# A two-layer vision kernel: new positions for the expert work, the lane sum and the step size inside the scan passes

## The chip, the cores and the metric

The kernel runs on one core of a Trainium2 chip. The metric is the device time of one execution in microseconds (us). The kernel before takes 6230.1 us, the median of three runs (6223.33 to 6236.14). Engines are named as the profile names them: PE (TensorE, with PEld its weight loads), DVE (VectorE), ACT (ScalarE), POOL (GpSimd) and SP (SyncE, which issues the DMAs).

## The reference

Four images of 384 channels by 32 x 32 positions go through two layers. Cut to what matters here:

```
# layer 0: selective scan in four directions, then a low-rank feed-forward net
x = x + L0_conv(ln(x))         # 4 directions x 384 channels x 16 states x 1024 positions
t = t + L0_ffn(ln(t))
# layer 1: selective scan in one direction on 768 channels, then a mixture of experts
x = x + L1_conv(ln(x))         # 1 direction x 768 channels x 16 states x 1024 positions
t = t + L1_ffn(ln(t))          # 4 experts, h = gelu(x w1 + b1), y = h w2 + b2, weighted by the gate

def scan_step(h, inp):         # the selective scan of both layers
    dtt, ut, bt, ct = inp
    h = h * exp(dtt * A) + (dtt * ut) * bt
    y = sum_over_states(h * ct)
```

Here dt = softplus(low-rank product + bias), and B, C and the low-rank part are one projection of the input.

## The kernel before

All images are done on one core, one after the other. The scans are done state by state with the position along the free axis: one scan instruction runs 512 positions (a half of an image) of 128 channels for one of the 16 states. The function `fused_scans` holds this. It is called seven times, and in six of the calls it carries guests: a part of the expert work of an earlier image, which fills engines that the scans leave free.

- Three **image passes** scan layer 0 in four directions. Each has 24 **lanes** (a lane is one direction, one half and one tile of 128 channels), a lane has 16 **steps** (one state each), so 384 steps. They carry 72 pairs of expert units.
- Four **mamba passes** scan layer 1: 12 lanes, 192 steps. The first carries nothing, the other three carry 24 pairs each.

Lanes come in groups, three to a group in an image pass and six in a mamba pass. A group is one half. Groups of the first half must keep the last state of every scan (DVE at L1064, ACT at L941); groups of the second half start from it.

Each engine runs its own program over the same step numbers and waits for the others by semaphores, in strict order. In step s (state n of its lane):

- ACT writes the decay exp(delta A) of the step into a PSUM bank (`decay`, L949).
- POOL multiplies du by B (`drive`, L1013).
- DVE scans (L1059), and in 11 of 16 steps multiplies by C (`weigh`, L1072); in the other five (n = 1, 4, 7, 10, 13) POOL multiplies (L1022).
- PE adds the product of the state into bank 0 by a transposing matmul against the identity (`add`, L851, 4 matmuls).

Four PSUM banks rotate over **places** (L681): the steps, and between them the projection, the step size ("delta") of the next lane, and the sum of the lane before. Whoever takes a place waits until the place four before it is vacated (`vacated`, L699). So ACT's decays are at most four places ahead of DVE; in a first half, where ACT also copies the last state of the product three steps back (`keep`, L939), three.

Around this, per lane:

- The sum of the lane before: ACT copies bank 0 (`copy_sum`, L951, at step COPY_AT), PE turns it back (`back`, L855, at BACK_AT, in the place before SUM_AT), DVE adds it to the output (`take`, L1074, at TAKE_AT). PE's first add of a lane waits for the copy (L847).
- The delta of the next lane: PE's `dt_product` (L830) four steps before `delta_at`, ACT's Abs, Exp and Ln (L925 to L937) and DVE's `delta` (L1040) one step after it. With DELTA_AT = 10 that is step 11. The decay four places after the delta's place, step 13, waits for DVE's delta.
- Before a new group, PE projects at step 0 (`project`, L820, 3 or 6 matmuls of 512 columns), ACT takes it at step 5 (L923).

The guests come in pairs of units of 128 hidden channels by 256 positions: PE `up` (L872, 3 matmuls a unit), ACT `gelu` (L962: a table load, two Gelus, and a load back to the Exp and Ln table at L993), PE `down` (L885, 3 matmuls a unit), and after six pairs DVE `evict` (L1088) and, two steps on, `accumulate` (L1094). After four experts SP stores the finished quarter and, in an image pass, reloads it from the next image (`exchange`, L760). Their steps come from a table, `pattern`: in an image pass ((1, 8, 9), (6, 13, 14), (11, 18, 20)) gives the steps of up, gelu and down of the three pairs of a lane (a number over 15 lies in the next lane), in a mamba pass ((1, 8, 11), (9, 16, 19)) those of two pairs. The units of a pair go up, and down, in two successive steps each. The last pair of an image pass goes down in steps 388 and 389 and its evict is at step 392, after the last scan (383); in a mamba pass the evict is at step 199, after 191.

## Time and profile before

| | |
|---|---|
| median of three runs | 6230.1 us |
| profiled execution, its own time | 6236.14 us |
| its span | 6234.3 us |
| busy: PE, DVE, POOL, ACT | 78%, 78%, 66%, 55% |
| image passes | 1350 to 2169, 2848 to 3667, 4340 to 5157 us |
| mamba passes | 856 to 1234, 2324 to 2724, 3822 to 4223, 5314 to 5715 us |
| image pass: scans of DVE, first to last | 1360.38 to 2150.60 us (790 us, 384 steps) |

Busy times are shares of the whole span. What one step costs is read inside a pass, from the instruction that makes DVE wait. The last expert work, for the fourth image, comes after the passes (from about 5800 us) and is PE's alone.

### The profile page before, as it was taken

The page shows a single profiled execution, that of the slowest core. Times are in us where ns is not written, and L with a number is a line of the kernel's source. Part 1 is how long each engine was busy: PE and PEld are TensorE (multiplying, and loading weights), DVE is VectorE, ACT ScalarE, POOL GpSimd, SP SyncE. Part 2 cuts the span into 40 slices and gives each one's busy share as a digit, 9 for nine tenths or more (in the row PEclk, how much of TensorE's full clock was granted, in tenths as well). Part 3 has the DMA queues.
Part 4 walks back from the last instruction along what each step waited for, and adds up shares of the span by engine and source line. Part 5 has one row for each costly group of instructions (what it writes and reads, how often), then busy time and mean ns, then how long its engine had stood idle before and what let it go on. Part 6 is the DMA issues. An engine that isn't in the chain of part 4 may idle for free. (4 is left out here: it accounts for less than half of the span.)

```text
span 6234.3 us, 68415 instructions
## 1 busy us (share of the span) xinstructions
PE 4887.2 (78%) x20704; PEld 3415.4 (55%) x20704; DVE 4834.7 (78%) x5344; ACT 3398.2 (55%) x5222; POOL 4083.9 (66%) x3001
## 2 busy tenths in 40 slices
PE   6777776668888877777888877776888887777999
PEld 2222244446666646545666645563666664565777
DVE  7999769848888758956988866994888885796544
ACT  4433434337777646635777754662777764564222
POOL 6999538828888618835888843890888881785211
PEclk8898875589999988887999988888999998888999
DMA  5555224327776506625776723651676760562110
GB/s 196 213 210 208 79 104 165 118 105 238 244 249 242 183 29 224 212 76 183 243 257 229 260 98 119 212 178 55 240 259 231 262 211 24 200 214 97 54 46 33
DMA packets 339330, 1059.64 MB, mean 170 GB/s; under 512 B 31330, under 2 KB 121442, under 8 KB 333832
## 3 DMA queue, kind: packets, MB, share of 16 engines
q1 hardware_dynamic: 338952, 1055.17, 48.7%
q8 instruction: 167, 2.74, 0.2%
q14 instruction: 211, 1.73, 0.1%
HBM read 1046.13 MB, written 8.91 MB: 169 GB/s over the span
## 5 line engine op out<-in xcount | busy, mean ns | idle before, releaser
L851 PE MATMUL banks<-ident,prod 128*128 128x128 f32 x5280 | 938.0, 309 | 675.1 <-DVE prod L1072 479.9
L851 PEld LDWEIGHTS banks<-ident,prod 128*128 128x128 f32 x5280 | 683.5, 156 | 1014.0 <-DVE prod L1072 812.4
L1013 POOL TENSOR_TENSOR h<-half_du_a,Bb 128x512 f32<-128x512 f32 x768 | 965.5, 1276 | 65.1 <-DMA Bb<-half_rows 38.4
L949 ACT ACTIVATE banks<-half_delta_a,A 128x512 f32<-128x512 f32 x1152 | 770.4, 686 | 432.9 <-DVE half_delta_a L1040 203.8
L1059 DVE TENSOR_TENSOR_SCAN banks<-banks,h 128x512 f32<-128x512 f32 x660 | 807.5, 1223 | 163.9 <-ACT banks L949 92.8
L1072 DVE TENSOR_TENSOR prod<-banks,half_C_a 128x512 f32<-128x512 f32 x792 | 547.7, 692 | 112.5 <-DMA half_C_a<-half_rows 17.2
L1022 POOL TENSOR_TENSOR h<-h,half_C_a 128x512 f32<-128x512 f32 x360 | 462.3, 1284 | 259.2 <-DVE half_carry_a L1064 188.5
L885 PE MATMUL banks<-Cb,w_a 128*128 128x256 f32 x2304 | 552.4, 380 | 2.3 <-ACT Cb L962 2.3
L1059 DVE TENSOR_TENSOR_SCAN banks<-banks,half_carry_a,h 128x512 f32<-128x512 f32 x396 | 506.1, 1278 | 52.6 <-ACT banks L949 38.3
L872 PE MATMUL banks<-big,w_a 128*128 128x256 f32 x1728 | 469.2, 417 | 85.3 <-ACT Cb L962 83.3
L403 PE MATMUL banks<-prod,ident 128*128 128x512 f32 x648 | 384.5, 735 | 186.3 <-DVE prod L545 141.0
L1013 POOL TENSOR_TENSOR h<-half_du_a,Cb 128x512 f32<-128x512 f32 x384 | 484.5, 1275 | 40.1 <-DVE banks L1059 31.2
L1013 POOL TENSOR_TENSOR h<-half_du_b,Bb 128x512 f32<-128x512 f32 x384 | 482.9, 1277 | 33.1 <-DMA Bb<-half_rows 20.0
L949 ACT ACTIVATE banks<-half_delta_b,A 128x512 f32<-128x512 f32 x576 | 385.2, 686 | 215.1 <-DVE half_delta_b L1040 101.9
L872 PEld LDWEIGHTS banks<-big,w_a 128*128 128x128 f32 x1728 | 339.2, 208 | 189.5 <-ACT Cb L962 93.8
L885 PEld LDWEIGHTS banks<-Cb,w_a 128*128 128x128 f32 x2304 | 411.8, 190 | 45.5 <-ACT Cb L962 3.2
L461 ACT ACTIVATE banks<-delta_first,A 128x1024 f32<-128x1024 f32 x192 | 214.6, 1118 | 382.8 <-DVE prod L545 318.8
L851 PE MATMUL banks<-ident,h 128*128 128x128 f32 x2400 | 408.8, 299 | 0.0
L962 ACT ACT_TABLE_LOAD x288 | 369.5, 1283 | 5.1
L993 ACT ACT_TABLE_LOAD x288 | 369.5, 1283 | 5.0
L1059 DVE TENSOR_TENSOR_SCAN h<-banks,h 128x512 f32<-128x512 f32 x300 | 365.2, 1217 | 7.5 <-POOL h L1013 3.8
L403 PEld LDWEIGHTS banks<-prod,ident 128*128 128x128 f32 x648 | 133.3, 224 | 430.7 <-DVE prod L545 255.2
(328 smaller groups left out, 10830.8 us busy)
## 6 DMA issues: line engine op xcount, KB each, us to landing
Bb<-half_rows SPq DMA_DIRECT2D x640, 512.0 KB, 4.2
Cb<-half_rows SPq DMA_DIRECT2D x320, 512.0 KB, 4.5
w_a<-w_in SPq DMA_DIRECT2D x256, 576.0 KB, 5.6
half_C_a<-half_rows SPq DMA_DIRECT2D x160, 512.0 KB, 7.4
w_b<-w_in SPq DMA_DIRECT2D x128, 576.0 KB, 5.7
Bb<-rows SPq DMA_DIRECT2D x96, 512.0 KB, 4.1
Cb<-rows SPq DMA_DIRECT2D x96, 512.0 KB, 3.8
half_C_b<-half_rows SPq DMA_DIRECT2D x80, 512.0 KB, 7.4
```

Of the source, the lines that this page charges most:

```text
L403: mm = eng.matmul(ps[:, c, :], m.ident[:, :], src[:, cols(c)], start=n == 0, stop=added(s) == (i + 1) * N, skip_group_check=True)
L461: eng.activation(slot(s), m.delta[:, i % 2, :], ACT.Exp, scale=lanes[i].A[:, a:a + 1]).then_inc(st.decay, 1)
L851: mm = eng.matmul(ps[:, 0, at], src[:, at], m.ident[:, :], start=n == 0 and k == 0, stop=added(s) == (i + 1) * N, is_transpose=True, skip_ ...
L872: mm = eng.matmul(hidden(u), g.w1[:, w % WRING, k, t * P:(t + 1) * P], g.un[:, k, at], start=k == 0, stop=k == CT - 1, skip_group_check=True)
L885: mm = eng.matmul(total(f), g.w2[:, w % WRING, t, f * P:(f + 1) * P], g.h[:, u % HRING, :], start=u % PER == 0 and f != 1, stop=u % PER == ...
L949: eng.activation(slot(s), m.delta[:, i % 2, :], ACT.Exp, scale=x.A(j, n)).then_inc(st.decay, 1)
L962: eng.activation(g.h[:, u % HRING, :], hidden(u), ACT.Gelu, bias=m.vec[:, b:b + 1]).then_inc(st.gelu, 1)
L993: eng.preload_act_table_set(EXP_LN)
L1013: eng.tensor_tensor(m.dBu[:, s % DRIVES, :], m.du[:, i % 2, :], m.B[b % BRING][:, cols(s % 2)], ALU.mult).then_inc(st.dbu, 1)
L1022: eng.tensor_tensor(h, h, m.C[:, s % N, :], ALU.mult).then_inc(st.pooled, 1)
L1059: eng.tensor_tensor_scan(flip(to), flip(slot(s)), flip(m.dBu[:, s % DRIVES, :]), initial, ALU.mult, ALU.add).then_inc(st.scanned, 1)
L1072: eng.tensor_tensor(prods[own(s) % PRODS], slot(s), m.C[:, n, :], ALU.mult).then_inc(st.prod, 1)
```

## The change

The `pattern` table goes. A pair v now starts at step v * 36 // 7 in an image pass and v * 15 // 2 in a mamba pass. Both its units go up in that step, its gelu is five steps on, both units go down seven steps on, and the evict of a finished expert is ten steps on. Pair 71 of an image pass starts at step 365 and its expert is evicted at 375; pair 23 of a mamba pass starts at 172, evict at 182. `LAST` is then the last scan step. COPY_AT goes from 3 to 4, BACK_AT from 4 to 2, TAKE_AT from 7 to 4, SUM_AT from 8 to 6. DELTA_AT goes; `delta_at` picks, in each lane, the first of the steps 8 to 11 whose ACT work is two steps or more from a gelu.

```diff
-    COPY_AT, BACK_AT, TAKE_AT, SUM_AT, DELTA_AT = 3, 4, 7, 8, 10
+    COPY_AT, BACK_AT, TAKE_AT, SUM_AT = 4, 2, 4, 6
...
-    def pair_at(v, part):
-
-        return v // len(pattern) * N + pattern[v % len(pattern)][part]
-
-    PAIRS_IN = UNITS // 2
-    ups = {pair_at(v, 0) + k: 2 * v + k for v in range(PAIRS_IN) for k in range(2)}
-    gelus = {pair_at(v, 1): v for v in range(PAIRS_IN)}
-    downs = {pair_at(v, 2) + k: 2 * v + k for v in range(PAIRS_IN) for k in range(2)}
-
-    evicts = {pair_at(v, 2) + 4: (v + 1) * 2 // PER - 1 for v in range(PAIRS_IN) if (v + 1) * 2 % PER == 0}
-    LAST = max([STEPS] + [s + 7 for s in evicts])
+    def pair_at(v):
+
+        return v * every[0] // every[1]
+
+    starts = {pair_at(v): v for v in range(UNITS // 2)}
+
+    def up_from(s):
+        return [2 * starts[s], 2 * starts[s] + 1] if s in starts else []
+
+    def gelu_from(s):
+        return [starts[s - 5]] if s - 5 in starts else []
+
+    def down_from(s):
+        return [2 * starts[s - 7], 2 * starts[s - 7] + 1] if s - 7 in starts else []
+
+    def evict_from(s):
+
+        return [(starts[s - 10] + 1) * 2 // PER - 1] if s - 10 in starts and (starts[s - 10] + 1) * 2 % PER == 0 else []
+
+    LAST = max(STEPS, pair_at(UNITS // 2 - 1) + 13)
...
     def delta_at(i):

-        return i * N + DELTA_AT
+        first = i * N + 8
+        return max(range(first, first + 4), key=lambda s: (min([abs(s + 1 - pair_at(v) - 5) for v in range(UNITS // 2)] +
+                                                               [2]), -s))
...
-                if s in ups:
-                    up(ups[s])
-                if s in downs:
-                    down(downs[s])
+                for u in up_from(s):
+                    up(u)
+                for u in down_from(s):
+                    down(u)
...
-                                ((1, 8, 11), (9, 16, 19)), before,
+                    fused_scans(p, ms, g, s_fused, mamba, DT1, half_rows, guests, (15, 2), before,
...
-                                ((1, 8, 9), (6, 13, 14), (11, 18, 20)), out, following=following, turn=(u, ut))
+                    fused_scans(p, half_scan_tensors(fused, name + "0"), g, s_fused, directions, CT, half_rows, guests, (36, 7),
+                                out, following=following, turn=(u, ut))
```

The loads of weights on SP and the stores follow the new steps in the same way. New lines stand nine lines further down, so `decay` is L958, `copy_sum` L964, the gelu L971 with its load back at L1002, `add` L860, `back` L869, `project` L835, `dt_product` L844, `up` L881 and `down` L894.

ACT, lane 4 of the image pass, a lane of the second half (lanes are counted from 0), from the copy of the sum on; L929, L933, L937 are Abs, Exp, Ln of the next delta:

```order
568 L955 ACTIVATE prod<-banks 128x512
569 L949 ACTIVATE banks<-half_delta_a,A 128x512 x5
570 L962 ACT_TABLE_LOAD
571 L962 ACTIVATE Cb<-banks,vec 128x256 x2
572 L993 ACT_TABLE_LOAD
573 L949 ACTIVATE banks<-half_delta_a,A 128x512 x3
574 L929 ACTIVATE half_du_a<-banks 128x512
575 L933 ACTIVATE half_du_a<-half_du_a 128x512
576 L937 ACTIVATE half_du_a<-half_du_a 128x512
577 L949 ACTIVATE banks<-half_delta_a,A 128x512 x2
578 L962 ACT_TABLE_LOAD
579 L962 ACTIVATE Cb<-banks,vec 128x256 x2
```

And now, the same lane:

```order
575 L964 ACTIVATE prod<-banks 128x512
576 L958 ACTIVATE banks<-half_delta_a,A 128x512 x3
577 L971 ACT_TABLE_LOAD
578 L971 ACTIVATE Cb<-banks,vec 128x256 x2
579 L1002 ACT_TABLE_LOAD
580 L958 ACTIVATE banks<-half_delta_a,A 128x512 x2
581 L938 ACTIVATE half_du_a<-banks 128x512
582 L942 ACTIVATE half_du_a<-half_du_a 128x512
583 L946 ACTIVATE half_du_a<-half_du_a 128x512
584 L958 ACTIVATE banks<-half_delta_a,A 128x512 x4
585 L971 ACT_TABLE_LOAD
```

Between Ln and the next gelu stand four decays instead of two, and the gelu ahead of Abs has moved closer to it.

ACT, the start of lane 11, the last lane of a group, around the copy of the sum, before:

```order
747 L962 ACT_TABLE_LOAD
748 L962 ACTIVATE Cb<-banks,vec 128x256 x2
749 L993 ACT_TABLE_LOAD
750 L949 ACTIVATE banks<-half_delta_a,A 128x512
751 L955 ACTIVATE prod<-banks 128x512
752 L949 ACTIVATE banks<-half_delta_a,A 128x512 x2
753 L923 ACTIVATE half_low_a<-banks 44x512
```

and now (L932 takes the projection):

```order
759 L958 ACTIVATE banks<-half_delta_a,A 128x512 x5
760 L971 ACT_TABLE_LOAD
761 L971 ACTIVATE Cb<-banks,vec 128x256 x2
762 L1002 ACT_TABLE_LOAD
763 L958 ACTIVATE banks<-half_delta_a,A 128x512
764 L964 ACTIVATE prod<-banks 128x512
765 L958 ACTIVATE banks<-half_delta_a,A 128x512
766 L932 ACTIVATE half_low_a<-banks 44x512
```

The gelu is now after step 3's decay instead of step 2's, and the copy after step 4's.

PE, the same start of lane 11, before: the add of step 0, the projection, and so on to the turning back (L860):

```order
870 L851 MATMUL banks<-ident,prod 128x128 x4
871 L826 MATMUL banks<-big,w0x 44x512 x3
872 L872 MATMUL banks<-big,w_a 128x256 x3
873 L851 MATMUL banks<-ident,prod 128x128 x4
874 L872 MATMUL banks<-big,w_a 128x256 x3
875 L851 MATMUL banks<-ident,prod 128x128 x4
876 L851 MATMUL banks<-ident,h 128x128 x4
877 L860 MATMUL banks<-ident,prod 128x128 x4
```

and now (L869 is the turning back):

```order
824 L860 MATMUL banks<-ident,prod 128x128 x4
825 L835 MATMUL banks<-big,w0x 44x512 x3
826 L894 MATMUL banks<-Cb,w_a 128x256 x6
827 L860 MATMUL banks<-ident,prod 128x128 x4
828 L869 MATMUL banks<-ident,prod 128x128 x4
829 L860 MATMUL banks<-ident,prod 128x128 x4
830 L860 MATMUL banks<-ident,h 128x128 x4
```

Both units of a pair now stand in one piece ahead of the add of step 2 and the turning back.

## Rows read from the trace of the kernel before

**Rows 1.** Stretches, image then mamba pass: busy PE, PEld, DVE, ACT, POOL; PEclk, DMA, GB/s.

```profile
1360.00:2155.00 795.00, 666.33 (x3430) 521.88 (x3431) 691.94 (x798) 568.47 (x901) 655.92 (x527) 0.94 0.71 243
2353.00:2715.00 362.00, 279.00 (x1386) 219.94 (x1386) 333.46 (x378) 233.67 (x387) 317.75 (x256) 0.86 0.59 198
```

**Rows 2.** Groups of DVE in image pass 1 (1360 to 2151 us): busy, mean ns | idle before, releasers.

```profile
L1059 DVE TENSOR_TENSOR_SCAN banks<-banks,half_carry_a,h 128x512 f32<-128x512 f32 x132 | 168.9, 1279 | 24.7 <-ACT banks L949 19.5 <-POOL h L1013 5.2
L1059 DVE TENSOR_TENSOR_SCAN banks<-banks,h 128x512 f32<-128x512 f32 x132 | 161.6, 1224 | 40.3 <-ACT banks L949 28.1 <-POOL h L1013 11.5
```

**Rows 3.** Timeline, image pass 1, lane 22 (second half): start us, us, engine, line [idle before].

```profile
2114.25 0.68 DVE L1040 SCALAR_TENSOR_TENSOR half_delta_a<-banks,half_du_a 128x512 f32<-128x512 f32 x1
2114.96 0.69 ACT L949 ACTIVATE banks<-half_delta_a,A 128x512 f32<-128x512 f32 x1 [3.97 <-DVE half_delta_a L1040]
2115.67 1.28 ACT L962 ACT_TABLE_LOAD   x1
2116.97 0.84 ACT L962 ACTIVATE Cb<-banks,vec 128x256 f32<-128x256 f32 x2
2119.12 2.52 ACT L949 ACTIVATE banks<-half_delta_a,A 128x512 f32<-128x512 f32 x4
2119.84 1.29 DVE L1059 TENSOR_TENSOR_SCAN banks<-banks,half_carry_a,h 128x512 f32<-128x512 f32 x1 [1.70 <-ACT banks L949]
```

**Rows 4.** Timeline, image pass 1, lane 8: from the product of step 0 to the take.

```profile
1628.94 0.69 DVE L1072 TENSOR_TENSOR prod<-banks,half_C_a 128x512 f32<-128x512 f32 x1
1633.41 1.08 PE L851 MATMUL banks<-ident,prod 128*128 128x128 f32 x4 [3.43 <-ACT prod L955]
1634.42 5.29 PE L826 MATMUL banks<-big,w0x 128*44 128x512 f32 x6
1635.95 1.23 DVE L1059 TENSOR_TENSOR_SCAN banks<-banks,h 128x512 f32<-128x512 f32 x1
1641.10 1.23 DVE L1059 TENSOR_TENSOR_SCAN banks<-banks,h 128x512 f32<-128x512 f32 x1 [3.09 <-ACT banks L949]
1643.65 0.60 PE L860 MATMUL banks<-ident,prod 128*128 128x128 f32 x4
1644.28 0.69 DVE L1937 TENSOR_TENSOR big<-big,banks 128x512 f32<-128x512 f32 x1
```

**Rows 5.** PE in two projections (stretches): us, PE busy, granted clock, DMA share, GB/s.

```profile
1634.40:1639.70 5.30, 5.30 (x8) 0.52 0.30 113
1536.40:1539.10 2.70, 2.70 (x8) 1.00 0.96 361
```

**Rows 6.** Timeline, PE: a pair in one piece, slower clock and full clock.

```profile
1383.23 4.67 PE L872 MATMUL banks<-big,w_a 128*128 128x256 f32 x12
2111.25 2.76 PE L885 MATMUL banks<-Cb,w_a 128*128 128x256 f32 x12
```

**Rows 7.** Timeline, DVE: group crossing of the mamba passes, with guests, then without.

```profile
2508.80 1.23 DVE L1059 TENSOR_TENSOR_SCAN banks<-banks,h 128x512 f32<-128x512 f32 x1 [2.03 <-ACT banks L949]
2513.28 0.75 DVE L1909 SCALAR_TENSOR_TENSOR big<-big,vec,banks 128x512 f32<-128x512 f32 x1 [1.30 <-PE banks L860]
1032.89 1.23 DVE L1059 TENSOR_TENSOR_SCAN banks<-banks,h 128x512 f32<-128x512 f32 x1 [3.37 <-ACT banks L949]
```

**Rows 8.** Timeline: end of image pass 1, then of the mamba passes without and with guests.

```profile
2155.23 0.69 DVE L1942 TENSOR_TENSOR big<-big,banks 128x512 f32<-128x512 f32 x1 [2.53 <-PE banks L860]
2168.96 1.28 ACT L232 ACT_TABLE_LOAD   x1 [11.03 <-PEq L717]
1226.63 1.28 DVE L1059 TENSOR_TENSOR_SCAN banks<-banks,half_carry_first,h 128x512 f32<-128x512 f32 x1
1233.67 2.36 DVE L1432 TENSOR_TENSOR big<-big 128x1024 f32<-128x1024 f32 x2 [0.32 <-PEq L717]
2709.68 1.28 DVE L1059 TENSOR_TENSOR_SCAN banks<-banks,half_carry_a,h 128x512 f32<-128x512 f32 x1
2724.13 1.22 DVE L1432 TENSOR_TENSOR big<-big 128x1024 f32<-128x1024 f32 x1 [3.57 <-PEq L717]
```

More of the change, by code:

```diff
@@ L563, in _, with fused_scans @@
             take(len(lanes) - 1)
-def fused_scans(p, m, g, st, directions, tiles, rows, guests, pattern, out, following=None, turn=None, load_ahead=None):
+def fused_scans(p, m, g, st, directions, tiles, rows, guests, every, out, following=None, turn=None, load_ahead=None):
     nc, ps, low = p.nc, m.ps, m.low
@@ L802, in _ @@
                             load_c(t, q)
-                if s - 4 in ups:
-                    u = ups[s - 4]
+                for u in up_from(s - 4):
                     if u % SLICE == SLICE - 1 and u // SLICE + WRING < UNITS // SLICE:
                         load_w1(u // SLICE + WRING)
-                if s - 4 in downs:
-                    u = downs[s - 4]
+                for u in down_from(s - 4):
                     if u % SLICE == SLICE - 1 and u // SLICE + WRING < UNITS // SLICE:
                         load_w2(u // SLICE + WRING)
-                if s - 6 in evicts and evicts[s - 6] % E == E - 1:
-                    exchange(evicts[s - 6] // E)
+                for k in evict_from(s - 6):
+                    if k % E == E - 1:
+                        exchange(k // E)
             if following is not None:
@@ L989, in _ @@
                     copy_sum(LANES - 1)
-                if s in gelus:
-                    gelu(2 * gelus[s])
-                    gelu(2 * gelus[s] + 1)
+                for v in gelu_from(s):
+                    gelu(2 * v)
+                    gelu(2 * v + 1)
                     eng.preload_act_table_set(EXP_LN)
@@ L1111, in _ @@
                     take(LANES - 1)
-                if s in evicts:
-                    evict(evicts[s])
-                if s - 2 in evicts:
-                    accumulate(evicts[s - 2])
+                for k in evict_from(s):
+                    evict(k)
+                for k in evict_from(s - 2):
+                    accumulate(k)
 def routing(p, m, g, late, st):
@@ L1918, in from_scans @@
                     guests = [] if before is None else [(slice(0, QUARTER), slice(L - QUARTER, L))]
-                    fused_scans(p, ms, g, s_fused, mamba, DT1, half_rows, guests,
-                                ((1, 8, 11), (9, 16, 19)), before,
+                    fused_scans(p, ms, g, s_fused, mamba, DT1, half_rows, guests, (15, 2), before,
                                 load_ahead=lambda eng, done: eng.dma_start(w_out[:, :, :], p.io["w_out"]).then_inc(done, 16))
@@ L1970, in scans @@
                     guests = [(slice(q, q + QUARTER), slice(q, q + QUARTER)) for q in range(0, L - QUARTER, QUARTER)]
-                    fused_scans(p, half_scan_tensors(fused, name + "0"), g, s_fused, directions, CT, half_rows, guests,
-                                ((1, 8, 9), (6, 13, 14), (11, 18, 20)), out, following=following, turn=(u, ut))
+                    fused_scans(p, half_scan_tensors(fused, name + "0"), g, s_fused, directions, CT, half_rows, guests, (36, 7),
+                                out, following=following, turn=(u, ut))
             def image(name, out, following):
```

## The prediction

> **What bounds the kernel now.** I read first the busy time by stretch. In an image pass DVE is busy 692 of 795 us, in a mamba pass with guests 333 of 362 [rows 1]: the scans set the time, more strictly in the mamba pass. So the question is which waits of DVE the change removes and which it adds. The groups of DVE's scans answer for image pass 1: 19.5 us of waits for ACT in the second halves, 28.1 in the first, and 5.2 and 11.5 for POOL [rows 2]; the mean scan, 1.22 to 1.28 us, is the same everywhere. The timeline then shows where they are; three places account for nearly all.
>
> (a) Behind the delta. DVE does the delta at step 11 (start 2114.25). ACT's decay 13 waits for it (2114.96) and at once the pair's gelu follows: table load, two Gelus, load back, until decay 14 at 2119.12. That is 3.45 us in which no decay is made, while DVE has only the steps 12 and 13 ahead of it; it waits 1.70 us [rows 3]. There are 22 such places in an image pass (lanes 1 to 22). Of the 47.6 us of waits for ACT in [rows 2] they are what (b) below leaves, 38, and some 4 of those put down to POOL, which is held by the same scans: 42 us, 1.9 each. The gelus at steps 8 and 2 cost DVE nothing.
>
> (b) At a crossing to a new group out of a first half (lanes 2, 8, 14, 20) ACT waits for PE's projection, and DVE at step 6 for ACT: 3.09 us in lane 8 [rows 4], the longest of the four, 9.4 us in all. In a mamba pass with guests the crossing costs 2.03 + 1.30 us, in the one without 3.37 [rows 7].
>
> (c) The end. An image pass's last take starts at 2155.23 and takes 0.69, but the next stage begins only at 2168.96 [rows 8], since the last downs, evict, store and reload come after the scans.
>
> **The change part by part.**
>
> *The tail.* The last evict is now at step 375 of 384, its accumulate at 377, six steps before the end. Store and reload, a part of the 13 us of (c), fit beside those six steps, over 10 us of scans. What is left is the end of the take (2155.92) to the next stage, 0.3 us where no guest stands between (the 0.32 in the row at 1233.67). Saved: 2168.96 - 2156.2 = 12.8 us a pass. In a mamba pass from the last scan to the next stage it is 14.45 us with guests and 7.04 without: saved 7.4 [rows 8]. Three of each: **-61 us**. If the cover were gone this would fall by at most itself.
>
> *Delta and gelu.* Starts at 36/7 put the gelus of the lanes at steps (5, 10, 15), (4, 9, 14), (3, 9, 14), (3, 8, 13), (2, 7, 13), (2, 7, 12), (1, 6, 11), (1, 6, 11), (0, 5, 10, 15), repeating every 9 lanes, and the delta's place D at 11, 10, 10, 9, 8, 8, 8, 8, 11. The decay D+3 waits for DVE's delta. So the distance that counts is from D to the next gelu: 4 in 16 lanes, 5 in three, 3 in lanes 6, 7, 15, 16. Distance 3 is the old case. At distance 4 one more decay is made first (0.65 us) and DVE has one more own step (2.02 us): 1.70 + 0.65 - 2.0 = 0.35 us, and 0.75 in a first half, where two more copies of a last state come in. At 5 nothing. Sum 8 x 0.75 + 8 x 0.37 + 2 x 2.4 + 2 x 1.7, about 17.5 us against 42: -24.5 a pass, three passes -73. In a mamba pass with guests the gelus at 8 and 16 met D = 10 at no cost; starts at 15/2 give distance 3 in lanes 1 and 9 and 4 in lanes 0 and 8: +5.2, three passes +16. Net **-57 us**. Its ends: no gain where new waits of ACT for the up fill the room (0), and all 47.6 + 16.7 us of [rows 2] in each pass gone (-193).
>
> A gelu one or two steps ahead of Abs, as now in most lanes, costs nothing: DVE needs the delta six steps after the gelu began, 10.4 us, and ACT's work until then is 3.45 + two decays + 1.9 us, 7 us.
>
> What the gelu's 3.45 us are made of matters. The rows show each load at 1.28 us and the Gelu starting right behind it (2115.67, then 2116.97) [rows 3]. The Trainium skill (ScalarE: Activation LUTs, What ACT_TABLE_LOAD costs) adds a drain of about 1380 ns to each switch, 2.66 us in all; the block would be 6.2 us. By that page the delta term would gain 3 x 3 us more, but each gelu ahead of the copy (below) would hold it 2.8 us longer, six lanes a pass, +50 us in all, and the sum would come out near 6290. The rows show no such drain, and I go by 3.45.
>
> *The take.* This is where it goes wrong. Take was at step 7, turning back at 4, copy at 3; now take is at 4, after a step that POOL weighs. From the end of the product of step 0 (1629.63) to where DVE would start the take now, the start of scan 5 (1635.95), are 6.3 us; before it was 14 us in this lane (1644.28) [rows 4]. Everything must fit into 6.3 us (6.5 with a copied state): copy, PE's add of step 0, whatever PE does at steps 0 and 1, the add of step 2, the turning back. And the copy comes a decay (0.65) later than before. PE's pieces: add 0.42, projection 2.77 at full clock and 5.29 where PE had stood idle 3.43 us (granted clock 1.00 against 0.52, the levels of 2.4 and 1.2 GHz) [rows 4, 5], a pair of units in one piece 2.5 (2.76 to its end; 4.67 early in the pass, where it ran slower) [rows 6], turning back and the signal 0.7.
>  - Lanes with nothing at steps 0 and 1, or with one pair: copy ends 1.3 (second half) or 2.2 us after the product; + 0.5 + 2.5 + 0.4 + 0.7 = 5.5 to 6.3. It just fits.
>  - A gelu at step 3 (lanes 2, 3, 11, 12, 20, 21) holds the copy: in a first half decay 3 waits for the product of step 0, so the copy ends at 0.3 + 0.69 + 3.45 + 0.69 + 0.58 = 5.7; then PE is cold. Lane 12 (pair down at 0): 5.8 + 0.8 + 4.4 + 1.3 = 12.3, wait 5 us. Lanes 3 and 21 start 2 to 3 us nearer: 2 us each.
>  - With the projection too: lanes 2 and 20, 5.8 + 0.7 + 5 + 2.5 + 1.2 = 15.2 against 6.5: 9 us each; lane 11 the same less a little: 8.
>  - Projection without that gelu: lane 14 has lane 8's chain of today less the ups: projection end 1639.71, + 0.6 for ACT's copy of it (the sum's place now stands four behind the projection's, so turning back waits for it), + 0.7, + 0.65: 5 us in lane 8's figures, 4.4 in lane 14's. Lane 17: 3. Lanes 5 and 8: 1 each (an evict in lane 8's first steps covers the rest).
>  - Pair up at 0 and pair down at 1 (lanes 9, 18): 1.3 + 0.5 + 5 + 1.1 = 8, wait 2 each.
>  Sum 48 us a pass, 144 in three. In a mamba pass with guests: the crossing 5.1 (its projection has 6 matmuls), lanes 6 and 7, where pairs go up and down in the same step, 1.5 each, lane 2, 1.6: 9.7, three passes 29. In the pass without guests 6.9. **+180 us.** Against it, the waits of (b) are covered by these: 9.4 x 3 + 3.33 x 3 + 3.4 = **-41 us**. The bounds of the 180: if PE were never cold and ACT a decay earlier, each of 7 lanes loses 2 to 2.5 us less and the rest 0.65, 110 us; if every chain were cold, 240; if the take found its sum ready outside the crossings, 75.
>
> *Nothing else:* the same instructions, weights and loads; up at s and gelu at s+5 leave PE's pair (3.4 us after the product) just ahead of ACT's wish (3.3 to 4.1 us after); PE's wait for the gelu before an up goes, but PE is not the bound.
>
> Sum: -61 - 57 + 180 - 41 = +21 us on the profiled execution (6236.1, span 6234.3), 6257. It lies 6 us above the median; on the median the same sum gives 6251, and I say **6250 us**. Own range 6205 to 6290.
>
> **The rivals.**
>  1. *Faster: the take mostly finds its sum.* If outside the crossings PE reaches the turning back in time, since it is idle before the copy anyway, the take costs some 75 us instead of 180: 6230 - 84 = 6146. For it: today the take waits for PE only at the end of a pass (2.53 us in [rows 8]) and at a mamba crossing [rows 7]. Against it: today it has 14 us, not 6.3, and PE's add at 1633.41 already stands 3.8 us behind the product [rows 4]. It decides from a chain under 6.3 us. With (a) wholly gone too it would be near 6080.
>  2. *Slower by more: PE's pieces of 2.5 us make ACT wait for the up.* ACT's gelu is now five steps behind the up, not seven. One more us of wait in each of 288 gelus, a third of it passed on to DVE where its margin is under 0.3 us: +60 to +90, 6310. For it: in a first half ACT's slack after a gelu is nearly nil. Against it: PE is busy 666 of 795 us [rows 1] and catches up.
>  3. *No change.* The gelus come nearer to other waits as far as they leave the delta (the gain of 57 halved), the take costs two thirds (120): -61 - 28 + 120 - 41, -10, 6220, within what can be told with the forecast's lower end.
>
> **How the numbers follow.** Chances: forecast 0.45, rival 1 0.28, rival 2 0.12, rival 3 0.15. About 0.2% (12 us) is what a measurement of this kernel can tell from no change. Of the forecast's range a tenth lies below 6218 and a fifth within 12 us of 6230; rival 1 is faster but for little; rival 2 slower; rival 3 half the same, half faster. Faster 0.04 + 0.26 + 0.07 = 0.37, same 0.09 + 0.02 + 0.08 = 0.19, slower 0.32 + 0.12 = 0.44. The range for 8 in 10 takes in most of rival 1 and the lower part of rival 2: 6130 to 6295.
>
> **What would show it.** In the new profile: no evict behind the last scan and under 1 us from the last take to the next stage (tail); waits of scans for ACT of some 17 us an image pass and mostly 0.4 to 0.8 each (delta); and a row that the old one lacks, the take (L1942, L1946) waiting for PE's turning back, about 48 us an image pass, 9 us where gelu 3 and a projection meet. The forecast is wrong if that row is under 20 us a pass (rival 1), or if ACT's gelu waits for PE's up by more than 20 us a pass (rival 2).

## The result: 6371 us, 2.3% slower

The kernel after takes **6370.95 us**, the median of four runs (6368.91 to 6376.02), against 6229.51 for the kernel before on the same chip. The ratio is 1.0228, with a 95% interval of 1.021 to 1.0246: 141 us slower. The forecast of 6250 us had the sign right but lies 120 us low, and its range (up to 6295) does not hold the time. The granted TensorE clock over the span is 0.867, 0.876 before. Two single executions in the experiments below, one of the kernel before (6375 us) and one of e15 (6452 us), ran at a lower granted clock (0.775 and 0.736) than all others (0.859 to 0.883), and the ratios leave them out.

The profiled execution has a span of 6367.5 us, 133.2 more than before. From the scans' starts in the two timelines:

| us | before | after |
|---|---|---|
| first to last scan, image passes | 790.2, 790.1, 788.8 | 826.9, 827.9, 833.7 |
| the same, mamba passes with guests | 372.6, 372.8, 372.3 | 396.2, 396.1, 396.2 |
| the same, mamba pass without | 357.9 | 361.2 |
| last scan to DVE's next stage, image | 22.7, 22.9, 23.0 | 12.0, 12.0, 12.3 |
| the same, mamba with guests | 14.5, 14.5, 15.9 | 7.0, 7.0, 7.0 |

The loops lost 193 us, the tails gave 56 back, and the rest of the kernel took 4 us less than before. Inside a pass of each kind (same columns as [rows 1], which they answer):

```profile
1367.90:2194.80 826.90, 666.48 (x3432) 536.68 (x3432) 697.92 (x800) 568.77 (x903) 659.31 (x526) 0.93 0.68 234
2370.80:2767.00 396.20, 295.68 (x1410) 237.19 (x1410) 342.60 (x390) 238.20 (x396) 326.54 (x262) 0.82 0.58 198
```

DVE is busy 698 us of the image pass, 6 more than before; the rest of the 37 us is waiting. DVE's groups in image pass 1, from 1367 to 2196 us (columns as in [rows 2], which the first two answer):

```profile
L1068 DVE TENSOR_TENSOR_SCAN banks<-banks,half_carry_a,h 128x512 f32<-128x512 f32 x132 | 168.6, 1277 | 6.3 <-POOL h L1022 3.4 <-ACT banks L958 2.9
L1068 DVE TENSOR_TENSOR_SCAN banks<-banks,h 128x512 f32<-128x512 f32 x132 | 161.3, 1222 | 27.7 <-POOL h L1022 16.5 <-ACT banks L958 10.6
L1950 DVE TENSOR_TENSOR big<-big,banks 128x512 f32<-128x512 f32 x11 | 7.4, 676 | 22.9 <-PE banks L869 22.8
L1945 DVE TENSOR_TENSOR big<-big,banks 128x512 f32<-128x512 f32 x6 | 4.1, 683 | 20.0 <-PE banks L869 20.0
L1941 DVE SCALAR_TENSOR_TENSOR big<-big,Dsum,banks 128x512 f32<-128x512 f32 x6 | 4.4, 734 | 4.6 <-PE banks L869 4.5
L1103 DVE TENSOR_TENSOR x<-x,prod 128x768 f32<-128x768 f32 x12 | 17.7, 1478 | 0.0
L1097 DVE SCALAR_TENSOR_TENSOR prod<-banks,vec,row_a 128x256 f32<-128x256 f32 x36 | 15.1, 475 | 9.7 <-PE banks L894 9.6
```

In the two groups of [rows 2] the scans' waits for ACT fell from 47.6 to 13.5 us, somewhat below the 17 that was forecast. The three lines of the take (L1950, L1945, L1941), which waited only at the end of the pass before, now wait 47.3 us for L869, the turning back, inside the pass, and the last take of the pass, which starts behind this window, 3.9 more. The evict (L1097) waits 9.6, of which 8.6 in lane 2, directly ahead of the take. These two rows are the new cost. The accumulate (L1103) is a surprise: 1478 ns each, against this row of before:

```profile
L1094 DVE TENSOR_TENSOR x<-x,prod 128x768 f32<-128x768 f32 x11 | 10.5, 954 | 0.0
```

The ends (timeline; compare [rows 8]) are image pass 1, then the first mamba pass with guests:

```profile
2194.83 1.28 DVE L1068 TENSOR_TENSOR_SCAN banks<-banks,half_carry_a,h 128x512 f32<-128x512 f32 x1
2200.79 0.69 DVE L1950 TENSOR_TENSOR big<-big,banks 128x512 f32<-128x512 f32 x1 [3.86 <-PE banks L869]
2201.77 1.28 ACT L232 ACT_TABLE_LOAD   x1 [2.18 <-PEq L727]
2767.02 1.28 DVE L1068 TENSOR_TENSOR_SCAN banks<-banks,half_carry_a,h 128x512 f32<-128x512 f32 x1
2774.06 1.23 DVE L1441 TENSOR_TENSOR big<-big 128x1024 f32<-128x1024 f32 x1 [0.32 <-PEq L727]
```

No evict follows the last scan, and the next stage begins 0.29 us behind the take.

### The profile page after: what moved, and what is told of

Read it like the earlier page. It is cut to its first block and busy times, and to the rows that moved or that the text cites. A ratio compares the mean times of both kernels' runs of the same rounds, so it can differ in the third digit from the quotient of the medians.

```text
span 6367.5 us, 68347 instructions
## 1 busy us (share of the span) xinstructions
PE 4895.7 (77%) x20704; PEld 3481.6 (55%) x20704; DVE 4857.6 (76%) x5344; ACT 3390.6 (53%) x5222; POOL 4099.9 (64%) x3001
## 5 line engine op out<-in xcount | busy, mean ns | idle before, releaser
L860 PE MATMUL banks<-ident,prod 128*128 128x128 f32 x5280 | 932.9, 311 | 883.6 <-DVE prod L1081 603.4
L860 PEld LDWEIGHTS banks<-ident,prod 128*128 128x128 f32 x5280 | 682.0, 158 | 1176.8 <-DVE prod L1081 908.5
L958 ACT ACTIVATE banks<-half_delta_a,A 128x512 f32<-128x512 f32 x1152 | 768.1, 685 | 432.4 <-DVE prod L1081 214.7
L894 PE MATMUL banks<-Cb,w_a 128*128 128x256 f32 x2304 | 576.9, 404 | 0.0
L894 PEld LDWEIGHTS banks<-Cb,w_a 128*128 128x128 f32 x2304 | 457.7, 205 | 94.5 <-issue 23.9
L958 ACT ACTIVATE banks<-half_delta_b,A 128x512 f32<-128x512 f32 x576 | 384.1, 685 | 217.0 <-DVE prod L1081 108.7
L881 PE MATMUL banks<-big,w_a 128*128 128x256 f32 x1728 | 425.6, 399 | 1.8 <-DMA w_a<-w_in 1.8
L860 PE MATMUL banks<-ident,h 128*128 128x128 f32 x2400 | 419.0, 304 | 0.0
L881 PEld LDWEIGHTS banks<-big,w_a 128*128 128x128 f32 x1728 | 337.9, 203 | 51.4 <-issue 3.3
```

What stands on the lines that cost most here:

```text
L860: mm = eng.matmul(ps[:, 0, at], src[:, at], m.ident[:, :], start=n == 0 and k == 0, stop=added(s) == (i + 1) * N, is_transpose=True, skip_ ...
L881: mm = eng.matmul(hidden(u), g.w1[:, w % WRING, k, t * P:(t + 1) * P], g.un[:, k, at], start=k == 0, stop=k == CT - 1, skip_group_check=True)
L894: mm = eng.matmul(total(f), g.w2[:, w % WRING, t, f * P:(f + 1) * P], g.h[:, u % HRING, :], start=u % PER == 0 and f != 1, stop=u % PER == ...
L958: eng.activation(slot(s), m.delta[:, i % 2, :], ACT.Exp, scale=x.A(j, n)).then_inc(st.decay, 1)
```

## The experiments

What each kernel changes, its median and its ratio to the kernel before (95% interval). Positions are copy, turning back, take, sum's place.

| | starts | positions | delta's place | us | ratio |
|---|---|---|---|---|---|
| before | old | 3, 4, 7, 8 | 10 | 6230 | 1 |
| after | new | 4, 2, 4, 6 | 8 to 11 | 6371 | 1.021 to 1.025 |
| e1 | new | 4, 2, **6**, 6 | 8 to 11 | 6273 | 1.005 to 1.009 |
| e2 | old | 4, 2, 4, 6 | 10 | 6364 | 1.020 to 1.023 |
| e3 | new | 3, 4, 7, 8 | 10 | 6210 | 0.996 to 0.998 |
| e4 | new, single units | 4, 2, 4, 6 | 8 to 11 | 6406 | 1.026 to 1.029 |
| e5 | new | 4, 2, 4, 6 | 10 | 6395 | 1.025 to 1.028 |
| e13 | new | **3**, 2, 4, 6 | 8 to 11 | 6249 | 1.002 to 1.004 |
| e10 | new | **3**, 2, **6**, 6 | 8 to 11 | 6194 | 0.993 to 0.996 |
| e9 | as e3, mamba down at 9 | 3, 4, 7, 8 | 10 | 6189 | 0.991 to 0.995 |
| e6 | new in image passes only | 3, 4, 7, 8 | 10 | 6174 | 0.990 to 0.993 |
| e7 | as e6, accumulate moved | 3, 4, 7, 8 | 10 | 6167 | 0.988 to 0.992 |
| e8 | as e7 | 3, 4, 7, 8 | 10 or 11 | 6145 | 0.984 to 0.988 |
| e11 | as e8, exchange later | 3, 4, 7, 8 | 10 or 11 | 6155 | 0.987 to 0.990 |
| e14 | as e8 | 3, 2, 6, 6 | 10 or 11 | 6157 | 0.986 to 0.990 |
| e15 | as e8, exchange split | 3, 4, 7, 8 | 10 or 11 | 6137 | 0.983 to 0.987 |

### Which part costs: e2, e3, e5

```diff
e2, on before:
-    COPY_AT, BACK_AT, TAKE_AT, SUM_AT, DELTA_AT = 3, 4, 7, 8, 10
+    COPY_AT, BACK_AT, TAKE_AT, SUM_AT, DELTA_AT = 4, 2, 4, 6, 10
e3, on after (e5 has the second edit alone):
-    COPY_AT, BACK_AT, TAKE_AT, SUM_AT = 4, 2, 4, 6
+    COPY_AT, BACK_AT, TAKE_AT, SUM_AT = 3, 4, 7, 8
...
-        return max(range(first, first + 4), key=...)
+        return i * N + 10
```

> The kernel before with only the positions of the sum changed to those of the kernel after (copy 4, turning back 2, take 4, sum's place 6); pattern and delta step stay. Theory A1 (the early take costs only where a gelu directly ahead of the copy, a pair in one piece on PE, or a projection lengthens the chain; the old pattern has single units and its gelu at step 2): crossings 4 x 5 us an image pass and 5.5 a mamba pass, less the 41 us of old crossing waits, about +40 us, 6270 us. Theory A2 (the early take costs as much under any pattern): the whole +190 us, 6420 us.

> The kernel after with the old positions of the sum (copy 3, turning back 4, take 7, sum's place 8) and the delta's place fixed at step 10: only the pairs' starts and pieces are new. Theory A (the sum is what costs): the tails save 50 us, the accumulates that meet POOL's work cost some 25, the products of step 9 that wait for PE 15, the delta's collisions with the gelu give back 20: about 6200 us. Theory C (the starts and the pairs in one piece are what costs, the sum only shows it): 6290 us or more.

> The kernel after with the delta's place fixed at step 10, as in the kernel before; starts and sum positions as after. It differs from the kernel of e3 (6210 us) in the four sum positions alone, and from the kernel after (6371) in the choice of the delta's step alone. Theory F (the 161 us between those two are the sum's, and the choice of the delta's step saves a little): 6385 to 6400 us. Theory G (a delta placed at step 8 brings its product, its three ACT passes and its place in the banks next to the sum's, and a good part of the 161 us is that): 6340 us or less.

e3 and e5 differ in the four positions alone: 6210 and 6395. **The sum's positions cost 186 us** under the new starts and 134 under the old ones (e2, between its two theories: 16 takes of image pass 1 wait 43.5 us, 5.4 to 6.8 at the four crossings out of a first half, some 2 in seven other lanes that its first theory had at nothing, and 2.5 at the end as before). The new starts alone gain 21 us, and the choice of the delta's step 24 (e5 to after), of which 17 are in the mamba passes (402 to 396 us each). So theory A of e3 and F of e5 hold: 6210 was expected as 6200, 6395 as 6385 to 6400. The two changes together cost 52 us more than apart (186 against 134): part of it is the gelu that the new starts put at step 3 and the copy at step 4 falls behind, as the next experiments show; the whole of it was not taken apart.

### The take or the copy: e1, e13, e10

```diff
-    COPY_AT, BACK_AT, TAKE_AT, SUM_AT = 4, 2, 4, 6
+    COPY_AT, BACK_AT, TAKE_AT, SUM_AT = 4, 2, 6, 6     # e1
+    COPY_AT, BACK_AT, TAKE_AT, SUM_AT = 3, 2, 4, 6     # e13
+    COPY_AT, BACK_AT, TAKE_AT, SUM_AT = 3, 2, 6, 6     # e10
```

> The kernel after with the take at step 6 instead of 4, nothing else changed (the copy stays at 4, the turning back at 2, the sum's place at 6). Theory A (the new positions of the sum are what costs): each wait of the take is cut by two steps, about 4 us. In image pass 1 the 13 waits of 0.8 to 7.9 us and the evict's 8.6 us fall by about 38 us, in a mamba pass with guests by 17, in the first by 4: -169 us in all, of which some 20 come back as waits of scans behind crossings, so about 6220 us. Theory B (PE is late in the new order whatever the take does, and only the name of the wait changes, since the decay four places on waits for the sum's place): less than half of it goes, 6290 us or more.

> The kernel of e1 (after with the take at step 6; 6273 us) with the copy of the sum at step 3 instead of 4. With the projection's place in the rotation, decay 4 waits at a crossing for the scan of step 1, decay 3 only for the product of step 0. Theory P (the copy behind decay 4 is the rest of what the sum's positions cost, since PE's adds, the projection and through it ACT's decay 6 wait for the copy): at the crossings 2 us each, elsewhere 0.65, the 24 us an image pass of scans that wait for ACT at step 6 halved: 6225 to 6240 us. Theory Q (the place of the sum at 6, ahead of step 6, is the rest, and the copy's step does nothing): within 10 us of e1.

> The kernel after with the copy of the sum at step 3 instead of 4, nothing else changed: the take stays at 4. With the take at 6 the copy's step was worth 79 us (6273 to 6194). Theory T (copy, PE's first add, turning back and take are one chain, so that what the copy gains the take gains in full, in every lane in which it waits): 13 waits an image pass and 8 a mamba pass shorter by 0.65 to 2.7 us each, 6290 to 6310 us. Theory U (two costs side by side: the copy holds PE's projection and ACT's step 6, the take has its own end from PE's other work at steps 0 to 2): less than half of the 79, 6335 us or more.

The take two steps later gives back 98 us, the copy one step earlier 122, both together 177, which is nearly all of the 186. The two overlap: with the take already at 6, the copy's step is worth 79 us (6273 to 6194). e1 lies between its two theories: the waits of the take go, but in image pass 1 scans of step 6 now wait 23.7 us for ACT. In e10 these are 8.9: theory P in its mechanism, though its size was too small (6194 us, 6225 to 6240 expected). e13 is on theory T's side and better than it gave (6290 at the least). The copy was the larger lever, and it is one step. Lane 11 of image pass 1 in the kernel after, from the product of step 0 (timeline):

```profile
1753.05 0.69 DVE L1081 TENSOR_TENSOR prod<-banks,half_C_a 128x512 f32<-128x512 f32 x1
1753.78 0.69 ACT L958 ACTIVATE banks<-half_delta_a,A 128x512 f32<-128x512 f32 x1 [2.37 <-DVE prod L1081]
1754.49 1.28 ACT L971 ACT_TABLE_LOAD   x1
1757.93 0.69 ACT L958 ACTIVATE banks<-half_delta_a,A 128x512 f32<-128x512 f32 x1
1758.56 0.58 ACT L964 ACTIVATE prod<-banks 128x512 f32<-128x512 f32 x1
1759.29 1.08 PE L860 MATMUL banks<-ident,prod 128*128 128x128 f32 x4 [5.80 <-ACT prod L964]
1760.30 3.81 PE L835 MATMUL banks<-big,w0x 128*44 128x512 f32 x6
1764.04 2.86 PE L894 MATMUL banks<-Cb,w_a 128*128 128x256 f32 x12
1767.17 0.60 PE L869 MATMUL banks<-ident,prod 128*128 128x128 f32 x4
1767.81 0.69 DVE L1945 TENSOR_TENSOR big<-big,banks 128x512 f32<-128x512 f32 x1 [7.66 <-PE banks L869]
```

The same lane in e13:

```profile
1734.98 0.69 DVE L1081 TENSOR_TENSOR prod<-banks,half_C_a 128x512 f32<-128x512 f32 x1
1736.34 0.58 ACT L964 ACTIVATE prod<-banks 128x512 f32<-128x512 f32 x1
1737.06 0.63 PE L860 MATMUL banks<-ident,prod 128*128 128x128 f32 x4 [1.65 <-ACT prod L964]
1737.62 2.77 PE L835 MATMUL banks<-big,w0x 128*44 128x512 f32 x6
1740.32 2.86 PE L894 MATMUL banks<-Cb,w_a 128*128 128x256 f32 x12
1743.45 0.60 PE L869 MATMUL banks<-ident,prod 128*128 128x128 f32 x4
1744.09 0.69 DVE L1945 TENSOR_TENSOR big<-big,banks 128x512 f32<-128x512 f32 x1 [1.70 <-PE banks L869]
```

After: decay 3 waits for the product of step 0, then comes the gelu of step 3, decay 4, and only then the copy (L964), 4.8 us behind the product's end. PE has stood idle 5.80 us and does its projection in 3.8 us instead of 2.8. The take waits 7.66. With the copy at 3 the copy is ahead of the gelu, 0.7 us behind the product; PE waits 1.65 and the take 1.70. In image pass 1 the waits of the six lanes with a gelu at step 3 (2, 3, 11, 12, 20, 21; the evict's in lane 2 counted) fall from 36.0 to 7.9 us, those of the others from 20.0 to 11.8: together 36 us, and that pass's loop is 36 us shorter (826.9 to 790.9).

### The starts: e9, e4, e6

```diff
e9, on e3 (mamba passes alone; the evict is three steps behind the down):
+    DOWN = 9 if turn is None else 7
e4, on after:
+        return [2 * starts[s - k] + k for k in range(2) if s - k in starts]            # up
+        return [2 * starts[s - 7 - k] + k for k in range(2) if s - 7 - k in starts]    # down
e6, on e3: the mamba passes get before's starts, gelu at 7, down at 10, single units
```

> The kernel of e3 (new starts, old sum positions, delta's step 10; 6210 us) with the down of a pair nine steps behind its up in the mamba passes instead of seven, and the evict at twelve; image passes as in e3. Starts at v * 15 // 2 lie 7 and 8 steps apart, so with seven every second pair goes down in the very step in which the next goes up, a piece of some 5 us on PE. Theory M (this piece is what the mamba passes lose: PE's adds behind it are late, and with them the copy, the turning back and the scan of step 4): their loops fall from 391 to about 378 us, three times, 6170 us. Theory N (they lose by the pair in one piece and by the gelu's place, wherever the down is): within 10 us of e3, 6200 to 6220 us.

> The kernel after with the units of a pair going up in steps s and s+1 and down in s+7 and s+8, as in the kernel before, instead of both in one step; all else as after. Theory D (PE's pieces of 2.5 us put the turning back off, and hold DVE's product of step 9 and the evict of step 3): the waits of the take outside the crossings lose about 1.3 us each, the products of step 9 their 5 us an image pass: 60 to 80 us less than after, about 6300 us. Theory E (the pieces lie in PE's idle time, and the chain over ACT's gelu and the copy is what is late): within 15 us of the kernel after, 6371 us.

> The kernel of e3 (new starts, old sum positions, delta's step 10) with the new starts in the image passes only; the mamba passes have the old pattern, with single units. In e3 the scan loop of an image pass took 782 us (790 before), that of a mamba pass with guests 391 to 394 (372.6 before), of which its shorter tail gave 7.4 back. Theory H (the two kinds of pass add up): 6210 - 3 x (19 - 7.4), about 6175 us. Rival: the mamba passes lose by something that they inherit from the image pass before them, and stay long: 6200 us or more.

In e3 an image pass's loop is 782, 779 and 776 us (790 before), a mamba pass's 391, 394 and 391 (372.6). e6 has 782 and 372.7 and lands on its expectation: the two kinds of pass add up. What the mamba passes lose is seen at PE in lane 4 of e3, where one pair goes up in the step in which the one before it goes down:

```profile
2466.56 4.26 PE L879 MATMUL banks<-late_un,w_a 128*128 128x256 f32 x12
2470.66 2.75 PE L892 MATMUL banks<-Cb,w_a 128*128 128x256 f32 x12
2473.25 0.60 PE L867 MATMUL banks<-ident,prod 128*128 128x128 f32 x4
2473.89 0.75 DVE L1916 SCALAR_TENSOR_TENSOR big<-big,vec,banks 128x512 f32<-128x512 f32 x1 [2.61 <-PE banks L867]
```

Seven us in one piece, and even a take at step 7 waits 2.61 us. With the down at 9 these waits are gone but for one of 0.6 us, and the loops are 383 to 385 us; e9 gains 21 us of the 40 that theory M gave, so it lies between its two theories (a repeated run of it took 6188). So the shared step is some two fifths of the mamba passes' loss (23 of 58 us in the loops); the rest (gelu beside delta in lanes 1 and 9, 4.8 us in e3, and scans of step 4) stays.

e4 contradicts both its theories: single units cost 35 us more. Its takes in image pass 1 wait 53.9 us instead of 47.3, its evicts 15.2 instead of 9.6, since the last down comes a step later and the evict doesn't. The waits view of ACT in that pass shows one more thing:

```profile
ACT Cb L971 <- PE banks L881: 30.9, 20, 3.5
```

The second unit now goes up a step later and the gelu is still five steps behind the first, so the gelus wait 30.9 us for the up instead of 12.2 in the kernel after. Where a gelu stands ahead of the copy, the copy waits with it; how much of the takes' waits that makes was not taken apart.

### Smaller places: e7, e8, e14, e11, e15

```diff
e7, on e6: accumulate at the first n of 1, 4, 7, 10, 13 that is two or more steps behind the evict
e8, on e7:
+        late = EVEN and any(pair_at(v) + 5 == i * N + 13 for v in range(UNITS // 2))
+        return i * N + (11 if late else 10)
e11, on e8: exchange ten steps behind the evict instead of six (not the last of a pass)
e15, on e8: store at six, wait for it and reload at eleven (not the last of a pass)
```

> The kernel of e6 with each accumulate moved to the first step, two or more after its evict, whose product POOL makes (n = 1, 4, 7, 10, 13). There POOL waits for the scan just ended, and the accumulate took 0.93 us in every such place of the traces; elsewhere it met a POOL instruction and took 1.5 to 2.06. Theory I (the two engines take turns when both work on operands in SBUF alone, so an accumulate beside a POOL instruction waits for it): accumulates of an image pass go from 16.2 to 11.5 us, of a mamba pass from 5.1 to 4: about 17 us less than e6. Theory J (the time is POOL's anyway: the drive or the product is put off instead, and the scans wait for it): within 6 us of e6.

> The kernel of e7 with the delta's place at step 11 in lanes of the image passes whose gelu is at step 13, where with place 10 the gelu stands right behind the decay that waits for the delta (step 14 waits 1.7 us in six lanes of e3). Theory K (only the order decay 13, gelu, decay 14 matters): Ln is then at step 12, the gelu before the waiting decay 14: six times 1.7 us less in each image pass, -25 to -30 us against e7. Rival L (the three delta passes and the gelu, 1.9 + 3.45 us, now follow each other with one decay between them, longer than ACT's lead): no gain, or up to 15 us more than e7.

> The kernel of e8 (6145 us: old sum positions 3, 4, 7, 8, mamba passes with the old pattern) with copy 3, turning back 2, take 6 and the sum's place 6. Theory V (the sum's place at 6 and the turning back queued at 2 cost nothing by themselves; only the copy behind decay 4 and the take at 4 did): 6135 to 6155 us. Rival W (the take at 6 still finds the sum late at the crossings, and the place four behind the projection's holds it): 6165 us or more.

> The kernel of e8 (6145 us) with the exchanges of the first two quarters of an image pass ten steps behind their evict instead of six; the last exchange stays at six. In the kernel after, POOL's drive of step 12 in lane 8 waits 6.4 us for its rows of B, and SP, which issues them, had waited before for PE's up and then 4.6 us for the store of the quarter, ahead of them in its queue. Theory R (the rows of B come late because of what stands ahead of them in SP's queue, and four steps later there is no wait for PE's up beside the store): the 4.4 to 4.8 us of that place go, 10 to 14 us less than e8. Theory S (the exchange blocks the queue for the same time wherever it stands): within 5 us of e8, with the wait at another step.

> The kernel of e8 with the exchanges of the first two quarters of an image pass in two parts: the store is issued where it was, six steps behind the evict, the wait for it and the reload five steps later. In e8 and e11 SP waits 3.8 and 9.4 us for the store, and DVE's scan waits for POOL, which lacks its rows of B, 4.8 us in lane 8 at step 12 and 6.3 us in lane 9 at step 0. Theory X (that wait in SP's queue is what makes the rows late): the stall of lane 8 goes and does not come back, 4 to 5 us an image pass, 6130 to 6135 us. Theory Y (the wait for PE's up, or the number of loads queued, is what makes them late): within 5 us of e8.

**Accumulate.** Two places of the kernel after, each with the POOL instruction beside it:

```profile
1584.37 2.50 POOL L1022 TENSOR_TENSOR h<-half_du_a,Cb 128x512 f32<-128x512 f32 x2
1585.62 2.06 DVE L1103 TENSOR_TENSOR x<-x,prod 128x768 f32<-128x768 f32 x1
1724.26 0.93 DVE L1103 TENSOR_TENSOR x<-x,prod 128x768 f32<-128x768 f32 x1
1724.49 1.83 POOL L1031 TENSOR_TENSOR h<-h,half_C_a 128x512 f32<-128x512 f32 x1 [0.74 <-DVE h L1068]
```

Whoever comes second waits: in the first place DVE's 0.93 us take 2.06, in the second POOL's 1.27 take 1.83. Ten of the twelve accumulates of that pass start under a POOL instruction, and each ends 0.81 or 0.82 us behind that instruction's end. In image pass 1 of e7 five of the six accumulates in second halves took 0.93, as theory I says. Those in first halves took 0.93 to 2.04, for there POOL waits for DVE's copy of the last state (L1073 in the kernel after) too and was in most of them still in a drive. The mamba passes' accumulates went from 5.1 to 3.9 us each, the first image pass's from 16.1 to 15.9. The medians are 7 us apart instead of 17, and the intervals of the two kernels overlap, so the gain in time is not shown. The Trainium skill (SBUF — State Buffer, SBUF: two separate sides) calls the port pair that the two engines share an exclusive lock, taken by a DVE operation with two SBUF inputs against a GpSimd operation that reads SBUF; these rows agree, 2.06 against 0.93 us.

**Delta's step.** e8 gained 22 us, theory K's 25 nearly: the scans of step 14 wait 1.6 us in an image pass instead of 9.4.

**Sum's place.** e14 is 12 us slower than e8, between V and W, with intervals that overlap. Once copy and take are right, place 6 gains nothing.

**Exchange.** SP and POOL in lane 8 of the kernel after, with the scan of step 12 (timeline), and then SP's wait in e11 (waits view, 1600 to 1690 us: total, times, longest):

```profile
1664.78 0.68 SPq L774 DMA_DIRECT2D out<-x  x1
1670.24 0.62 SPq L777 DMA_DIRECT2D x<-x_in  x1
1676.22 1.26 POOL L1022 TENSOR_TENSOR h<-half_du_a,Bb 128x512 f32<-128x512 f32 x1 [6.44 <-DMA Bb<-half_rows]
1677.59 1.23 DVE L1068 TENSOR_TENSOR_SCAN banks<-banks,h 128x512 f32<-128x512 f32 x1 [5.65 <-POOL h L1022]
```

```profile
SPq L786 <- DMA out<-x: 9.4, 1, 9.4
```

SP issues the store at 1664.78 and stands until 1670.24 before it issues the reload; the rows of B for POOL queue behind it, and the scan waits 5.65 us for POOL. In e11 that stall is gone from lane 8 and stands in lane 9 at step 0 (6.3 us), and SP's wait is longer, 9.4 (3.8 in e8): theory S in its mechanism, though the median is 10 us above e8 where it gave five. e15, where SP issues the reload five steps later and no longer stands for the store between the two, leaves 1.2, 0 and 0 us of 4.8, 4.1 and 3.9 in lane 8 of the three passes: theory X. Its 8 us below e8 are within overlapping intervals; it is the stalls that show the cause. **e15 at 6137 us is 1.5% faster than the kernel before** (0.983 to 0.987) and the best of all kernels run.

## Why the forecast missed

Its steps, one by one, on the profiled executions (forecast, then measured):

- **Tail, -61: -56.** 12.8 us an image pass forecast, 10.8 measured, 7.4 a mamba pass as forecast (8.9 in the last). The last take's own wait grew from 2.53 [rows 8] to 3.86 us, which the forecast left as it was: 1.3 of the 2 us that are missing. It also forgot that the twelfth evict and accumulate, 1.3 and 1.5 us of DVE, only move into the loop.
- **Delta and gelu, -57: about +4.** This is the first step that failed. The new starts change the loops by 26 us more (e3: image -8, -11, -13, mamba +18, +22, +18) and the choice of the delta's place by 22 less (e5 to after). The scans' waits for ACT behaved: 13.5 us in the two groups that answer [rows 2], where 17.5 was forecast. But an image pass paid most of it back in places that the forecast had at nothing: accumulates, most of them beside POOL, +5.7 with the twelfth; rows of B behind the exchange, 5.2 (4.0 and 2.4 in the other two passes); the evict in lane 2, 5.6 (all of e3, image pass 1). And of the mamba passes' loss the forecast saw the gelu beside the delta, +5.2 (4.8 in e3), not what a spacing of 7 does with a down at 7: up and down in one step, 7 us in one piece on PE. (The row of waits behind the delta that it started from has 23 places in image pass 1, not 22: lane 0 waits 1.9 us too. Their 41.3 us were counted rightly.)
- **Take and crossings, +180 - 41 = +139: +186 (e3 to e5).** The mechanism was right: lanes 2, 11, 12 and 20 of image pass 1 waited 8.6, 7.7, 4.9 and 7.9 where 9, 8, 5 and 9 was forecast, and no scan of step 6 waits for ACT at a crossing any more. The 186 us are net of those. The size was short. The image passes of the kernel after have 56.0, 55.4 and 62.7 us of these waits inside their loops (lane 2's stands before the evict), 48 forecast; the mamba passes with guests 20.4, 21.0 and 19.7, 9.7 forecast; the first mamba pass 5.2 at its crossing (6.9). That is 240 us in all, not 180, and as much as the forecast's own bound for every chain cold. (Two of its entries are lower than its own working: lane 12 comes to 5.8 and lane 14, in lane 8's figures, to 5.7, where it wrote 5.) Lanes 3, 8, 9, 18 and 21, forecast at 1 to 2 us, waited 3.3 to 4.2. In lane 8 the projection is slow (3.70 us); in the others a pair is PE's first piece behind the wait for the copy and the add, and took 4.0 to 4.5 us. In lanes 9 and 18 the forecast took 2.5 us for it:

```profile
1690.17 0.63 PE L860 MATMUL banks<-ident,prod 128*128 128x128 f32 x4 [3.43 <-ACT prod L964]
1690.64 4.44 PE L881 MATMUL banks<-big,w_a 128*128 128x256 f32 x12
1694.92 2.75 PE L894 MATMUL banks<-Cb,w_a 128*128 128x256 f32 x12
```

```profile
1690.70:1694.90 4.20, 4.20 (x13) 3.40 (x13) 3.93 (x5) 1.29 (x2) 4.13 (x4) 0.59 1.02 406
1695.00:1697.50 2.50, 2.50 (x13) 2.15 (x12) 0.20 (x1) 2.35 (x4) 2.42 (x3) 1.00 1.02 392
```

Lane 9 of image pass 1, timeline and then stretches: after 3.43 us idle the same 12 matmuls take 4.44 us at a granted clock of 0.59, then 2.75 at 1.00 (the last three columns of the stretches are clock, DMA share, GB/s). In the mamba pass's lane 6 they took 5.00 us. The forecast charged the slower clock to the projections and to the gelu's lanes only.
- **The order of the two terms.** Taken the other way round, the sum's positions first (e2) and the rest behind them, the take's term is +134 against +139, and delta and gelu have +63 (6364 to 6371 us, with the tails' 56 taken out) against -57. So the delta-and-gelu term fails in either order, and how much the take's term misses depends on it.
- **What it said of the copy** was right as a mechanism (the gelu of step 3 holds it), but it priced its later step at one decay, 0.65 us, in its bounds too, and never asked what the copy would be worth ahead of that gelu. The copy's step alone is worth 122 us (e13).
- **"Nothing else": wrong**, by the accumulates, the exchange and the 12.2 us that ACT's gelu now waits for the up in image pass 1 (0.5 before; waits view of ACT; 13.7 in the first mamba pass with guests, 12.2 to 14.9 in all six passes with guests):

```profile
ACT Cb L971 <- PE banks L881: 12.2, 9, 3.1
ACT Cb L971 <- PE banks L881: 13.7, 11, 4.2
```

Of the rivals, 1 (the take finds its sum) is out: 47 us, not under 20. Rival 2 named a real wait, under its bound of 20 us a pass, and its total of 6310 is the nearest to the result; but that nearness is luck, for what made up the rest was not its mechanism. Its mechanism is seen at work in e4 (30.9 us). Rival 3 doubted the gain behind the delta rightly, though it halved it where nothing was left of it, and it priced the take too low (120). Of the gelu's 3.45 us: the row at 1754.49 again shows a load of 1.28 us, and decay 4 follows at 1757.93. The drain by which the Trainium skill (ScalarE: Activation LUTs, What ACT_TABLE_LOAD costs) would have made the sum 6290 is not in these rows either.

## What to carry over

A step number says where an instruction stands in its engine's queue, not when it runs: before moving one by a step, list what it moves behind. Here the copy went behind one more decay in every lane and, in six lanes of an image pass, behind a gelu too, and everything that PE had for the lane hung on it. When a cadence (7 or 8 steps) and an offset (7) meet, look for the steps in which two pieces fall together; and before crediting a shorter tail, charge the loop with the work that moves into it.

## What the runs showed of the hardware

- A DVE addition with all operands in SBUF that starts under a POOL instruction ends 0.81 us behind it (ten accumulates of image pass 1): 0.93 us became 0.97 to 2.06. When it starts first, POOL's 1.27 us became 1.83. DVE's products and scans, which read a PSUM bank, kept their 0.69 and 1.22 to 1.28 us beside POOL.
- PE's clock after a wait of a few us was a cost in many lanes: the same 12 matmuls took 2.75 us at a granted clock of 1.00, and 4.44 at 0.59 after 3.43 us idle.
- A wait for a DMA inside SP's queue (3.8 to 9.4 us for a store) is felt steps later by an engine that needs nothing of that store.
